# First attention: a context piece is emptied one place further forward in the queues of ScalarE and VectorE

## The edit

In ScalarE's queue `fill_hi(far, 0)` moves ahead of `turned(b, 0)`. In VectorE's queue `fill_lo(far, 0)` moves ahead of `key_lo(nxt, 1)`. TensorE's queue, the banks and all operations stay as they are.

```diff
@@ ScalarE, batch(b)
                 key_hi(nxt, 0)
                 exp(b, 1)
                 key_hi(nxt, 1)
+                fill_hi(far, 0)
                 turned(b, 0)
-                fill_hi(far, 0)
 
                 fill_hi(far, 1)
                 turned(b, 1)
@@ VectorE, batch(b)
                 fill_lo(nxt, 5)
                 key_lo(nxt, 0)
                 turned(b, 0)
+                fill_lo(far, 0)
                 key_lo(nxt, 1)
 
-                fill_lo(far, 0)
                 row_max(b, 2)
                 fill_lo(far, 1)
                 turned(b, 1)
```

## The computation

```python
# x: (32, 100, 512), xf = ctx_768: (32, 722, 384)
q = (x @ Wq + bq).reshape(B, Tx, HEADS, HEAD_DIM).transpose(0, 2, 1, 3)
k = (xf @ Wk + bk).reshape(B, Txf, HEADS, HEAD_DIM).transpose(0, 2, 1, 3)
v = (xf @ Wv + bv).reshape(B, Txf, HEADS, HEAD_DIM).transpose(0, 2, 1, 3)
scores = jnp.einsum('bhqd,bhkd->bhqk', q * SCALE, k)
probs = jax.nn.softmax(scores, axis=-1)
attn = jnp.einsum('bhqk,bhkd->bhqd', probs, v)
...
out = x + out + ffn          # then the second cross-attention, on out
```

## Where the time went without the edit

| what | value |
|---|---|
| time, median of 3 runs | 2829.78 us (2828.36 to 2831.61) |
| profiled execution, its own time | 2834.5 us |
| profiled execution, its span | 2832.7 us |
| TensorE matmul busy | 2739.3 us, 97% of the span |
| VectorE busy | 1638.9 us, 58% |
| ScalarE busy | 1593.6 us, 56% |
| TensorE's share of the chain of work that ended last | 89% |
| VectorE's share of that chain | 5% |

### Profiler output for the unedited kernel

One profiled execution on the slowest core, in us unless ns is written; L12 is line 12 of the kernel. 1 busy time (PEld: TensorE's weight loads), 2 busy tenths in 40 slices (PEclk: granted clock), 3 DMA queues, 4 the chain that ended last, 5 costly groups with the idle time before them and its releaser, 6 DMA issues.

```text
span 2832.7 us, 62087 instructions
## 1 busy us (share of the span) xinstructions
PE 2739.3 (97%) x24324; PEld 2368.3 (84%) x24324; DVE 1638.9 (58%) x3017; ACT 1593.6 (56%) x3438; POOL 290.7 (10%) x365
## 2 busy tenths in 40 slices
PE   8989999999999999999999989999999999799999
PEld 6978888888888888888888868888888988699998
DVE  4146666666666666666666655655545463666664
ACT  2346666666666666666666654433333333477775
POOL 0000000000000000000000001222131312222222
PEclk9999999999999999999999979999999999799999
DMA  6411111111111111111111143251514141755552
GB/s 216 159 55 47 30 47 30 47 30 47 30 47 30 46 30 46 31 46 31 45 31 32 28 89 118 72 125 38 125 38 110 53 96 46 173 156 160 157 160 60
DMA packets 276234, 209.46 MB, mean 74 GB/s; under 512 B 148497, under 2 KB 243089, under 8 KB 275986
## 3 DMA queue, kind: packets, MB, share of 16 engines
q1 hardware_dynamic: 275986, 205.89, 27.8%
HBM read 166.44 MB, written 39.41 MB: 73 GB/s over the span
## 4 chain that ended last, share of the span: by engine, by line
PE 89%; DVE 5%; issue 2%; DMA 2%; ACT 1%; POOL 0%; SPq 0%; POOLq 0%; DVEq 0%; ACTq 0%
PE a_ps L707 14%; PE a_ps L694 14%; PE a_ps L738 11%; PE t_ring L1306 10%; PE t_acc L1312 9%; PE a_ps L725 5%; PE a_ps L756 5%; PE b_sc L1886 4%; PE b_sc L1863 3%; PE a_ps L679 2%; PE b_ff L1896 2%; PE t_ring L1287 2%; PE b_tp L1851 2%; PE q_pq L424 2%; DMA t_w_raw<-in_L_xattn_W_dram 1%
## 5 line engine op out<-in xcount | busy, mean ns | idle before, releaser
L986 DVE TENSOR_REDUCE a_nmax<-a_ps 100x1 f32<-100x722 f32 x512 | 459.1, 902 | 117.1 <-PE a_ps L725 117.1
L994 DVE COPY a_pT<-a_ps 128x300 f32<-128x300 f32 x512 | 238.8, 466 | 387.4 <-PE a_ps L738 386.5
L863 ACT ACTIVATE a_pr<-a_ps,a_nmax 100x722 f32<-100x722 f32 x512 | 440.4, 861 | 23.0 <-DVE a_nmax L986 17.7
L707 PE MATMUL a_ps<-wv_hl,a_cT 128*128 128x512 f32 (+1 forms) x1728 | 436.9, 400 | 0.0
L738 PE MATMUL a_ps<-ident,a_pr 100*128 100x100 f32 (+1 forms) x3072 | 365.9, 255 | 18.2 <-DVE a_cT L963 14.1
L707 PEld LDWEIGHTS a_ps<-wv_hl,a_cT 128*128 128x128 f32 (+1 forms) x1728 | 304.0, 182 | 71.5 <-issue 0.2
L738 PEld LDWEIGHTS a_ps<-ident,a_pr 100*128 100x128 f32 (+1 forms) x3072 | 287.8, 139 | 88.3 <-issue 75.9
L854 ACT ACTIVATE a_pT<-a_ps 128x300 f32<-128x300 f32 x512 | 215.9, 422 | 200.1 <-PE a_ps L738 194.3
L1306 PE MATMUL t_ring<-t_zT,t_w 128*128 128x320 f32 x1920 | 295.8, 309 | 0.7 <-DVE t_w L1440 0.6
L1306 PEld LDWEIGHTS t_ring<-t_zT,t_w 128*128 128x128 f32 x1920 | 289.2, 189 | 7.1 <-DVE t_w L1440 1.0
L1312 PE MATMUL t_acc<-t_w,t_h_hl 128*128 128x512 f32 x1200 | 285.7, 390 | 0.0
(11 more groups left out here) (155 smaller groups left out, 3802.0 us busy)
## 6 DMA issues: line engine op xcount, KB each, us to landing
cn<-in_ctx_dram SPq DMA_DIRECT2D x48, 960.0 KB
t_w_raw<-in_L_xattn_W_dram SPq DMA_DIRECT2D x96, 256.0 KB, 2.8
b_cn<-in_ctx_dram SPq DMA_DIRECT2D x16, 960.0 KB
folded_queries<-t_wide SPq DMA_DIRECT2D x10, 960.0 KB, 5.5
b_tq<-folded_queries SPq DMA_DIRECT2D x64, 150.0 KB
xn<-in_x_dram SPq DMA_DIRECT2D x8, 800.0 KB
queries<-q_q SPq DMA_DIRECT2D x8, 800.0 KB, 4.5
a_qn<-queries SPq DMA_DIRECT2D x32, 200.0 KB, 5.4
```

The costliest lines, as they stand in the source:

```text
L707: last = nc.tensor.matmul(out[0:rows_of(t), :], cT[b.par][:, x, k, P * t:P * t + rows_of(t)], keep.wv_hl[:, y, k, :], start=(k, x, y) == ( ...
L863: nc.scalar.activation(pr[:, h % 4, :].rearrange("n (c m) -> n c m", c=2), scores(h % 2), ACT.Exp, bias=nmax[:, b.par, h:h + 1], accum_out ...
L986: nc.vector.tensor_reduce(nmax[:, b.par, h:h + 1], scores(h % 2), AX.XY, ALU.max, negate=True).then_inc(max_ready, 1)
L994: nc.vector.tensor_copy(pT[:, (h // 4) % 2, h % 4, 0:TB, :], turned_half(h, 0)[:, 0:AV].rearrange("p (t n) -> p t n", n=N)).then_inc(pT_re ...
```

## A guess before measuring

TensorE was taken to bound the first attention, waiting once a period for VectorE. Removing 30 waits of 0.47 us takes 14.1 us off; expected 2815.5 us, range 2809 to 2823 us.

## Timing with the edit

About level: a run takes 0.44% less time than it did.

| | before | with the change |
|---|---|---|
| time, median of 7 runs | 2831.61 us (2828.36 to 2833.04) | 2816.56 us (2815.43 to 2821.85) |
| ratio to before, 95% interval | | 0.9956, 0.9946 to 0.9966 |
| profiled execution, its own time | 2834.5 us | 2815.43 us |
| its span | 2832.7 us | 2813.7 us |
| TensorE / VectorE / ScalarE busy | 2739.3 / 1638.9 / 1593.6 us | 2733.0 / 1637.5 / 1595.4 us |

The medians differ by 15.1 us; the ratio says 12.5 us (9.6 to 15.3 us). The busy time of each engine differs by less than 0.3%, and VectorE's share of the chain has shrunk by a point.

What follows compares the result with a forecast made beforehand.

Steps and rivals of the forecast that it cites:

- The sum: First attention, TensorE's wait before turning head 1: 30 periods times 0.47 us, 14.1 us off.
- the bank was the wait: Turning head 1 needs bank 3, where `f0` still lies; TensorE waits 0.47 us a period for VectorE.
- VectorE's order and ScalarE's order are both needed: `fill_lo(far, 0)` goes before `key_lo(nxt, 1)`; `fill_hi`, about half a microsecond, fills ScalarE's idle 0.28 us, ready in time.
- When the bank comes free: `f0` leaves bank 3 about 0.50 us earlier, at 848.13 us; TensorE could start turning head 1 at 848.27 us.
- the key piece may leave its bank later: `k1` leaves bank 2 about 0.5 us later, near 848.6 us; weighted values want it near 848.95 us, without waiting.
- the case that was feared: Later `key_lo` and ScalarE copy of head 0 cost, say, 0.7 us a period: about 2837 us; chance of slower 0.04.
- ScalarE's copy of head 0: ScalarE's `turned(b, 0)`, behind `fill_hi`: delayed by some 0.2 us, with `q0` still free before `q1` is turned.
- The slack further on: TensorE's later places in the period have 0.04 to 0.1 us to spare at the tightest, an estimate.
- The count: TensorE's wait before turning head 1 was to go in 30 periods, 0.47 us each.

## Review

### Why the prediction was right, and where its steps missed

**The main cause.** Once in each of 29 steady periods (one period per batch) TensorE wanted to turn the probabilities of head 1 into a PSUM bank in which a context piece still lay, because VectorE emptied a key piece (`key_lo(nxt, 1)`) before that context piece (`fill_lo(far, 0)`). In the trace before, that wait was 14.1 us in 30 times; with the change it is gone, those periods are 0.46 us shorter, and 29 times 0.46 us is 13.3 us. The medians fell by 15.1 us in one comparison and 14.2 us in the other, the ratios give 12.5 us (9.6 to 15.3) and 14.2 us (9.6 to 19.0). The forecast was 2815.5 us; measured were 2816.6 and 2817.6 us.

**That the number came so close is in part luck.** The sum, 14.1 us off 2829.78 us, the median of the first three runs, gives 2815.7 us. The median of all seven runs is 2831.61 us, 1.8 us higher, and the periods together gave 0.8 us less than forecast: 2831.6 less 13.3 would be 2818.3 us. The medians fell by another 1 to 2 us that the steady periods do not explain, and this brought the time back towards the forecast. Where these came from is not shown; the interval of the ratio has room for them as scatter.

**That the bank was the wait: right, and shown.** With both queues left as they were and only the two halves of head 1 exchanged between their banks, the kernel took 2822.1 us against 2831.7 us, and the stretch behind the wait shrank by 0.32 us a period. Had only the order of the work on VectorE and ScalarE counted, whatever bank it empties, that edit would have done nothing.

**That VectorE's order and ScalarE's order are both needed: right.** A context piece is emptied in two steps: ScalarE copies its high part, then VectorE subtracts that to get the low part. The prediction said that the high part would be there in time because ScalarE's copy moves forward too. With VectorE's half alone the kernel took 2834.6 us: VectorE stood idle for 0.36 us a period until ScalarE had made the high part, and TensorE still waited 12.7 us in all. With ScalarE's half alone it took 2832.2 us, and the wait was 14.1 us as before. Neither half saves time, together they save some 13 us. The Trainium skill, "PSUM — Partial Sum Buffer", section "Engine vs sequencer instructions", says that the queues of ScalarE and VectorE are strict first-in-first-out. The trace with VectorE's half alone agrees: during those 0.36 us the key piece that came next in VectorE's queue lay ready, and VectorE did not start it.

**When the bank comes free: right.** Forecast was that TensorE could begin to turn head 1 at 1.20 us after the start of the score ahead of it (848.27 less 847.07); in the trace after it began at 1.19 us.

**That the key piece may leave its bank later: right.** The weighted values that take that bank next were forecast to begin near 848.95 us, 1.88 us after the score; in the same view, the chain, they began at 843.95 us, 1.89 us after it, without a wait. VectorE's next row maximum starts 1.46 us after the score in both traces, as forecast. So the case that was feared, in which the later key piece holds up the values by more than was won, did not arise.

**ScalarE's copy of head 0: mis-sized, harmless.** With the context piece's high part put ahead of it, this copy was to start about 0.2 us later. It started 0.10 us after the score before and after the change; the idle 0.28 us took the whole extra copy, since in this trace ScalarE's next operation begins some 0.1 us before the one ahead of it is booked as ended (841.32 plus 0.56 is 841.88, and the next starts at 841.78).

**The slack further on: mis-sized.** The prediction gave TensorE's later places 0.04 to 0.1 us to spare. At the tightest there was none: TensorE reaches the third key piece of the next batch (`k2`) some 0.05 us too early, as its bank still holds the first half of head 1. VectorE ends that at 844.80 plus 0.46, so 845.26 us, and the keys start at 845.41 us. VectorE begins that copy 2.74 us after the score in both traces, so the 0.50 us won at the turning become 0.46 us in the period.

**The count: 30 was one too many.** The forecast took 0.47 us off in each of 30 periods. In the first period the wait moved to the next bank and cost as much there. Before, TensorE waited 0.47 us for the one and 0.48 us for the next; after, 0.98 us for the next alone:

```profile
188.14 0.55 PE L679 MATMUL a_ps<-ident,cn 128*128 128x128 f32 x3 [0.48 <-DVE a_cT L963]
```

```profile
189.12 0.55 PE L679 MATMUL a_ps<-ident,cn 128*128 128x128 f32 x3 [0.98 <-DVE a_cT L963]
```

The first row is of the kernel before, the second of the changed one. That period has no weighted values of a batch before between the two places, so nothing gives VectorE time to empty the second bank. In the later periods those values take 1.2 us and just cover it. So 29 times 0.46 us, 13.3 us, stands where 30 times 0.47 us, 14.1 us, was forecast; the two errors are 0.8 us together.

### What to carry to other kernels

Empty the PSUM banks in the order in which TensorE wants them back, and read that order off the tenants of each bank, not off the order in which they were filled. Where a piece passes through two engines in turn, move it in both queues: here each half alone saved nothing. After such a move look at the next bank, since a wait that goes may come back there, as it did in full in the first period and by 0.05 us in each of the others.

### What the runs showed of the hardware that was not expected

In the first period, with VectorE's half alone, TensorE stood idle for 0.42 us, worked for 0.71 us and stood idle again for 0.98 us; after that the granted TensorE clock fell. It is the third figure from the end, 0.92 and 0.74 in these rows (columns: stretch, its us, busy us and instructions of each engine, granted clock, DMA share, GB/s):

```profile
185.00:190.00 5.00, 3.60 (x33) 2.65 (x31) 4.06 (x8) 3.51 (x9) 0.00 (x0) 0.92 0.65 177
190.00:195.00 5.00, 5.00 (x37) 4.51 (x37) 2.43 (x5) 2.44 (x6) 0.00 (x0) 0.74 0.01 2
```

From 189.30 to 192.10 us it was 0.50, the lower of its two levels (1.2 of 2.4 GHz). There the nine key matmuls that follow the wait took 3.05 us instead of 1.73, and the first period 1.92 us more than before. In the changed kernel the 0.98 us came alone, and both stretches were granted 1.00; so they were in the kernel before, with 0.47 and 0.48 us of idle time. This is one profiled execution: that the two waits together brought the clock down is not shown, and whether this explains the possible loss of some 3 us with VectorE's half alone is open, as that execution's own time (2831.73 us) is below the median of its kernel (2834.64 us).

The end of the attention varies with the clock too. Over the first 32 us from the start of the last period the granted clock was 0.71 before, 0.74 with ScalarE's half alone, 0.77 with the two banks exchanged, 0.83 with VectorE's half alone and 0.86 in both profiles of the change; the period took 32.54, 31.39, 30.26, 29.53, and 28.43 and 28.55 us. What sets the clock there is not shown. Of the 19.0 us between the spans of the two profiles, before and after, 13.3 us lie in the steady periods, 4.1 us in the last period and the rest, 1.6 us, outside these; the medians, over several executions, differ by 15.1 us.
